# Reordered first step and first pair, with half of the h batches issued from ScalarE's queue

## What was changed

The four first x blocks go on the sync queue in the order in which they are needed, where ScalarE's queue had two of them; one warm-up matmul goes; the adapter gather for quad 3 moves from the sync queue to GpSimd. In step 0 and 1 a second tile `t_f_odd` alternates with `t_f`, the banks of the adapter products are dealt out anew, and the lists of ScalarE and VectorE are reordered. In stage two the sync queue takes the loads of the first pair in another order, ScalarE issues the even h batches from number 6 on, and the conversions of Wd (`WDT3`), of the last step and of h batch 1 stand earlier in the lists.

```diff
-AD_SLOT_AFTER = ((4, 5, 6, 6), (1, 2, 4, 5))
+AD_SLOT_AFTER = ((4, 5, 6, 6), (2, 3, 4, 5), (1, 2, 4, 5))   # pairs 0, 1, 2 and later
-SPINS = 7
+SPINS = 6
+        t_f_odd = at("t_f_odd", 207360, [QR, 2, QT])
-        T_BANKS = [RT, RA[1], RT, RB[1]]
+        T_BANKS = [RT, RA[1], RB[1], RT]
+        def t_tile(i):
+            return t_f_odd if i < QUADS and i % 2 else t_f
...
@@ sync
             sp.dma_start(xst[B11][:, :], xg[0, :, B11]).then_inc(x_in[B11], 16)
-            sp.dma_start(xst[B12][:, :], xg[0, :, B12]).then_inc(x_in[B12], 16)
+            for k in (B21, B12, B22):
+                sp.dma_start(xst[k][:, :], xg[0, :, k]).then_inc(x_in[k], 16)
...
             gather_a_first(2)
-            gather_a_first(3)
...
+            load_h(1)
             load_n4()
-            load_h(1)
             load_wd21()
             load_h(2)
             load_h(3)
+            load_h(4)
             load_wdt3()
-            load_h(4)
             load_h(5)
             load_wd22()
-            load_h(6)
             store_odd(STEPS - 1)
             for n in range(3, PAIRS * PRODUCTS):
                 p, i = divmod(n, PRODUCTS)
-                if n + 4 < PAIRS * PRODUCTS:
+                if n + 4 < PAIRS * PRODUCTS and n % 2:
                     load_h(n + 4)
...
@@ gpsimd
             gather_a(0, 1)
+            gather_a(0, 3)
...
@@ scalar
-            act.dma_start(xst[B21][:, :], xg[0, :, B21]).then_inc(x_in[B21], 16)
-            act.dma_start(xst[B22][:, :], xg[0, :, B22]).then_inc(x_in[B22], 16)
...
             def copy_p1(s):
                 act.wait_ge(p1_done, s + 1)
                 if s == 1:
-                    act.wait_ge(t_masked, QUADS)
+                    act.wait_ge(t_masked, 3)
...
+            def load_h_even(n):
+                p, i = divmod(n, PRODUCTS)
+                act.wait_ge(h_lo_done, n - 3)
+                act.wait_ge(h_stored[i], 16 * KC * (p // PPG + 1))
+                act.dma_start(h_raw[n % 4][:, :, :], h_dram[p, i]).then_inc(h_in[n % 4], 16)
...
             t_hi(0, 2)
+            copy_p1(1)
+            t_hi(0, 3)
             bq_rest(0, 1)
             w_hi_sum(1, 1)
-            t_hi(0, 3)
-            copy_p1(1)
             keep_p5_first()
             silu_1(0)
             keep_u2(1)
+            x_first(NT4)
             silu_2(0)
             copy_u3(1)
-            x_first(NT4)
...
             silu_1(s)
+            h_hi(1)
+            silu_2(s)
             wd_hi(WDN4)
             ad_hi(0, 2)
-            silu_2(s)
             for n in range(PAIRS * PRODUCTS):
...
-                if n == 0:
-                    h_hi(1)
                 if n + 2 < PAIRS * PRODUCTS:
                     h_hi(n + 2)
+                if n >= 2 and n % 2 == 0 and n + 4 < PAIRS * PRODUCTS:
+                    load_h_even(n + 4)
+                if n == 2:
+                    wd_hi(WDT3)
...
-                if n == 3:
-                    wd_hi(WDT3)
...
@@ vector
             t_mask(0, 0)
+            t_mask(0, 1)
             x_add(0, 0, None)
             t_lo(0, 0)
-            t_mask(0, 1)
             for k in range(4):
                 w_add(1, k)
             t_lo(0, 1)
             w_lo_raw(1)
             bq_lo(0, 0)
+            t_mask(0, 2)
             x_first(T1)
-            t_mask(0, 2)
+            t_mask(0, 3)
             w_lo_sum(1, 0)
+            t_lo(0, 2)
             x_first(T2)
-            t_lo(0, 2)
-            t_mask(0, 3)
+            t_lo(0, 3)
             bq_lo(0, 1)
             x_first(T3)
-            t_lo(0, 3)
             w_lo_sum(1, 1)
+            x_add(0, 3, None)
             keep_c22_first()
+            x_first(NT4)
             make_h1(0)
-            x_add(0, 3, None)
             make_h2(0)
-            x_first(NT4)
...
             make_c22(s)
             make_c12(s)
+            h_lo(1)
+            make_h2(s)
+            make_h1(s)
             wd_lo(WDN4)
...
-                if n == 0:
-                    h_lo(1)
-                    make_h2(STEPS - 1)
-                    make_h1(STEPS - 1)
+                if n == 5:
+                    td_add(0, 0)
+                    td_mask(0, 0)
                 if n + 2 < PAIRS * PRODUCTS:
                     h_lo(n + 2)
+                if n == 2:
+                    wd_lo(WDT3)
...
-                if n == 3:
-                    wd_lo(WDT3)
...
@@ tensor, lora_a
-                if g or q == 2:
-                    pe.wait_ge(t_masked, i - 1 if g == 0 else i)
+                if g or q == 3:
+                    pe.wait_ge(t_masked, i if g else 1)
```

More of the change, by code:

```diff
@@ L666, in t_hi @@
                 t, c, side = t_st[g % 2], slice((1 - h) * P, (2 - h) * P), slice(h * P, (h + 1) * P)
-                hi(t[0:64, pair, 2 * h, :, :], t_f[:, :, :]).then_inc(t_hi_done, 1)
-                hi(t[64:96, pair, 2 * h, :, :], t_f[32:64, :, :])
-                hi(t[64 * h:64 * h + 32, pair, 1, :, side], t_f[0:32, :, c]).then_inc(t_rest_done, 1)
+                hi(t[0:64, pair, 2 * h, :, :], t_tile(i)[:, :, :]).then_inc(t_hi_done, 1)
+                hi(t[64:96, pair, 2 * h, :, :], t_tile(i)[32:64, :, :])
+                hi(t[64 * h:64 * h + 32, pair, 1, :, side], t_tile(i)[0:32, :, c]).then_inc(t_rest_done, 1)
             def copy_p1(s):
@@ L926, in _ @@
                     for part in range(4):
-                        if i == AD_SLOT_AFTER[p > 0][part]:
+                        if i == AD_SLOT_AFTER[min(p, 2)][part]:
                             ad_hi(p + 1, part)
@@ L1005, in t_mask @@
                 dve.wait_ge(t_done, i + 1)
-                if i:
-                    dve.wait_ge(t_lo_done, 2 * i)
-                    dve.wait_ge(t_rest_done, i)
+                before = i - 1 if i < QUADS else i
+                if before > 0:
+                    dve.wait_ge(t_lo_done, 2 * before)
+                    dve.wait_ge(t_rest_done, before)
                 bank = T_BANKS[q] if g == 0 else RT
@@ L1011, in t_mask @@
                     rows = slice(u * QR, (u + 1) * QR)
-                    m = dve.tensor_tensor(t_f[:, u, :].rearrange("p (b t) -> p b t", t=SEQ),
+                    m = dve.tensor_tensor(t_tile(i)[:, u, :].rearrange("p (b t) -> p b t", t=SEQ),
                                           bank[rows, 0:QT].rearrange("p (b t) -> p b t", t=SEQ),
@@ L1021, in t_lo @@
                 dve.wait_ge(t_hi_done, i + 1)
-                lo(t[96:P, pair, 2 * h, :, :], t_f[32:64, :, :], t[32:64, pair, 2 * h, :, :]).then_inc(t_lo_done, 1)
-                lo(t[64 * h + 32:64 * h + 64, pair, 1, :, side], t_f[0:32, :, c], t[0:32, pair, 2 * h, :, c])\
+                lo(t[96:P, pair, 2 * h, :, :], t_tile(i)[32:64, :, :], t[32:64, pair, 2 * h, :, :]).then_inc(t_lo_done, 1)
+                lo(t[64 * h + 32:64 * h + 64, pair, 1, :, side], t_tile(i)[0:32, :, c], t[0:32, pair, 2 * h, :, c])\
                     .then_inc(t_lo_done, 1)
@@ L1399, in _ @@
                 if i == 5:
-                    td_add(p, 0)
-                    td_mask(p, 0)
+                    if p:
+                        td_add(p, 0)
+                        td_mask(p, 0)
                     td_lo(p, 0)
@@ L1422, in _ @@
                     make_y(p - 1, 1)
-                if i == AD_SLOT_AFTER[p > 0][1] and more:
+                if i == AD_SLOT_AFTER[min(p, 2)][1] and more:
                     make_ad_diff(p + 1)
@@ L1476, in lora_a @@
                                   src[:, n], start=k == 0, stop=k == KT - 1)
-                if i == 3:
+                if i == 2:
                     m = pe.matmul(bank[:, QT:D], w_hi[0][:, 0:P], xo_hi[0][:, 0:QT], start=False, stop=True,
```

## What the kernel has to compute

```python
gate = x @ Wg + (x @ Ag[idx]) @ Bg[idx]
up   = x @ Wu + (x @ Au[idx]) @ Bu[idx]
h    = silu(gate) * up
x    = x + h @ Wd + (h @ Ad[idx]) @ Bd[idx]
x    = x + einsum('bct,bcd->bdt', x, W1[idx])
```

## Where the time went without the edit

| what | before |
|---|---|
| median of 3 runs | 1152.94 us (1149.47 to 1153.05) |
| the profiled execution's own time | 1152.06 us |
| its span in the trace | 1150.3 us |
| PE busy | 1128.6 us (98%) |
| DVE, ACT, POOL busy | 898.8, 731.1, 468.7 us |
| PE busy, span 60 to 715 us | 655.00 of 655.00 us |
| PE busy, span 830 to 1130 us | 300.00 of 300.00 us |
| PE busy, 30 to 40 us; granted clock | 7.05 of 10 us; 0.83 |
| DVE busy, 40 to 60 us | 18.05 of 20 us |
| PE busy, 780 to 785 us; granted clock | 2.63 of 5 us; 0.87 |
| PE busy, 785 to 790 us; granted clock | 4.78 of 5 us; 0.79 |
| mean DMA share, 755 to 780 us | 1.03 to 1.09, at 355 to 385 GB/s |

### Its profile

One profiled execution on the slowest core, in us unless ns is written; L12 is line 12 of the kernel. 1 busy time (PEld: TensorE's weight loads), 2 busy tenths in 40 slices (PEclk: granted clock), 3 DMA queues, 4 the chain that ended last, 5 costly groups with the idle time before them and its releaser, 6 DMA issues.

```text
span 1150.3 us, 19648 instructions
## 1 busy us (share of the span) xinstructions
PE 1128.6 (98%) x6491; PEld 1004.9 (87%) x6491; DVE 898.8 (78%) x1535; ACT 731.1 (64%) x1159; POOL 468.7 (41%) x542
## 2 busy tenths in 40 slices
PE   8799999999999999999999999988999999999998
PEld 7688888888888888888888888888999999999998
DVE  7878878878888888788788888877777677777775
ACT  6766867866777776777687677755444444444443
POOL 7344234235322345324224323326545544555450
PEclk9999999999999999999999999999999999999999
DMA  8396566587665489656569767697787778777772
GB/s 272 111 305 186 165 195 200 181 274 213 193 202 183 119 275 320 191 171 208 177 188 342 231 217 225 192 321 271 279 255 241 246 236 268 245 240 248 256 245 74
DMA packets 190630, 257.72 MB, mean 224 GB/s; under 512 B 18914, under 2 KB 145554, under 8 KB 190402
## 3 DMA queue, kind: packets, MB, share of 16 engines
q1 hardware_dynamic: 158448, 167.10, 45.9%
q0 software_dynamic: 31792, 88.33, 24.3%
q10 hardware_dynamic: 290, 1.05, 0.2%
HBM read 186.15 MB, written 70.25 MB: 223 GB/s over the span
## 4 chain that ended last, share of the span: by engine, by line
PE 93%; DVE 2%; DMA 2%; issue 1%; ACT 1%; SPq 0%; POOL 0%; POOLq 0%; DVEq 0%; ACTq 0%
PE ps L1448 18%; PE ps L1449 17%; PE ps L1450 17%; PE ps L1626 9%; PE ps L1628 9%; PE ps L1627 9%; PE ps L1457 8%; PE ps L1475 3%; DMA h_raw<-h_dram 1%; PE ps L1639 1%; PE ps L1647 1%; PE ps L1648 1%; PE ps L1649 1%; DMA xst<-xg 1%; DVE hl L937 0%
## 5 line engine op out<-in xcount | busy, mean ns | idle before, releaser
L553 POOL DMA_INDIRECT bq_raw<-b,b_rows x192 | 223.9, 1166 | 423.7 <-PE ps L1457 374.4
L1448 PE MATMUL ps<-xo_hi,w_hi 128*128 128x512 f32 x882 | 350.3, 397 | 6.1 <-ACT ps L679 3.0
L1449 PE MATMUL ps<-xo_lo,w_hi 128*128 128x512 f32 x882 | 346.4, 393 | 0.0
L1450 PE MATMUL ps<-xo_hi,w_lo 128*128 128x512 f32 x882 | 344.6, 391 | 0.0
L1448 PEld LDWEIGHTS ps<-xo_hi,w_hi 128*128 128x128 f32 x882 | 166.9, 189 | 41.5 <-ACT ps L679 5.0
L1450 PEld LDWEIGHTS ps<-xo_hi,w_lo 128*128 128x128 f32 x882 | 166.0, 188 | 36.8
L1449 PEld LDWEIGHTS ps<-xo_lo,w_hi 128*128 128x128 f32 x882 | 166.8, 189 | 26.4
L612 ACT ACTIVATE hh<-h_raw 128x1024 fp32r<-128x1024 f32 x112 | 118.0, 1053 | 101.4 <-PE ps L1628 68.8
L937 DVE TENSOR_TENSOR hl<-h_raw,hh 128x1024 fp32r<-128x1024 f32 x112 | 137.1, 1224 | 54.9 <-ACT hh L612 50.4
L1457 PEld LDWEIGHTS ps<-t_st,bq 128*128 128x128 f32 x768 | 117.1, 189 | 15.5
L1457 PE MATMUL ps<-t_st,bq 128*128 128x256 f32 x768 | 121.9, 281 | 0.0
(11 more groups left out here) (190 smaller groups left out, 2491.6 us busy)
## 6 DMA issues: line engine op xcount, KB each, us to landing
h_raw<-h_dram SPq DMA_DIRECT2D x112, 512.0 KB
h_dram<-hs SPq DMA_DIRECT2D x128, 256.0 KB
raw<-packed SPq DMA_DIRECT2D x58, 512.0 KB
h_dram<-h_f SPq DMA_DIRECT2D x96, 256.0 KB
xs<-x POOLq DMA_DIRECT2D x16, 512.0 KB, 5.9
y_out_dram<-xs POOLq DMA_DIRECT2D x30, 256.0 KB, 3.9
xst<-xg SPq DMA_DIRECT2D x14, 512.0 KB, 8.5
bq_raw<-b,b_rows POOLq DMA_INDIRECT x192
```

The source lines that it names most:

```text
L553: pool.indirect_dma_start(bq_raw[n % 2][:, pair, part, :, :].rearrange("r k c -> r (k c)"), None, b_table[piece_of(g, k)], bass.IndirectOf ...
L1448: pe.matmul(bank, st[0], mv[0], start=start and kk == 0, stop=False, skip_group_check=True)
L1449: pe.matmul(bank, st[0], mv[1], start=False, stop=False, skip_group_check=True)
L1450: m = pe.matmul(bank, st[1], mv[0], start=False, stop=kk == 1, skip_group_check=True)
```

## Timing with the edit

The edit hardly moved the run time (-0.40%).

| what | before | after |
|---|---|---|
| median of 13 runs each | 1151.41 us (1148.30 to 1153.41) | 1146.48 us (1144.01 to 1149.47) |
| ratio | | 0.9960, 95% interval 0.9948 to 0.9972 |
| the profiled execution's own time | 1152.06 us | 1148.52 us |
| its span | 1150.3 us | 1146.9 us |
| PE busy | 1128.6 us | 1126.5 us |

The kernel is faster by 0.40% (0.28 to 0.52%), about 4.6 us; 8.5 us were forecast. In these two executions the whole difference is there before stage two begins, and stage two takes as long as before.

A forecast was written before the change was run, and what follows sets the result against it. TensorE, busy 1128.6 of 1150.3 us, was taken to set the time, so only its waits could shrink: 3.5 us at the start plus 5 us in stage two's first pair, 1152.9 - 8.5 = 1144.4 us, range 1138.5 to 1150.

The forecast's parts named there:

- Where the change can win: Whole kernel: TensorE has no gap from 60 to 715 and 830 to 1130 us, so only its waits elsewhere can shrink.
- The start, forecast 3.5 us: Start of the kernel: TensorE's waits of 2.0 us for weights and 3.0 us for the first product's copy shrink, 3.5 us in all.
- Earlier first weights: Start: with the x blocks in one queue, the first weights and x land earlier, by an estimated 1 us.
- Most of the 3.0 us: Start: TensorE's wait for the first product's copy mostly goes, as the copy needs three masks and precedes the fourth split.
- VectorE, named as the next limit: Start: VectorE, busy 18.05 us between 40 and 60 us, keeps its work, so part of the gain returns as later waits.
- The reduced clock behind the wait: Start: the reduced clock (0.83) behind TensorE's 3.0 us wait for the copy should mostly go with that wait.
- The first pair, forecast 5 us: First pair of stage two: TensorE's waits of 3.1, 2.9 and 2.0 us shrink and an adapter wait is cut, together 5 us.
- The term for WDT3: First pair of stage two: batch 4 ahead of WDT3 and WDT3 converted two batches' work earlier save 3 to 4 of 8.0 us.
- The clock term: First pair of stage two: about 1 us of slow clock behind TensorE's waits should go.
- The adapter rows: Stage two: the wait for adapter rows at 802.04 us, now one slot later, cost TensorE under 2 us; counted as 1.
- The way to the other side: First pair of stage two: ScalarE held 3.08 us per even batch, three batches, costing some 9 us: 1153.5 or more; slower 0.08.

## Review

### Why the prediction was right on the whole and wrong in its sizes

The main cause of the measured gain of 4.6 us (0.28 to 0.52% of the time) is the start of the kernel. With the changed start alone the kernel took 1147.11 us against 1151.09, 4.1 us less by the ratio (2.6 to 5.5); the new lists of the first two steps alone gave 3.1 us (1.8 to 4.4), and an estimated half or more of that is TensorE's clock, which was halved less often. The first pair of stage two is the smaller part by these numbers, though the intervals overlap: alone it gave 3.0 us (1.5 to 4.5), and in the changed kernel, beside the start, what is left for it is 0.5 us by one measurement of the whole (4.6 us) and 2.0 us by the other (6.1 us).

The time forecast, 1144.4 us, came out 2.1 us below the measured median of 1146.48. That is nearer than the parts deserve, and in part luck: the gain of 8.5 us was 3.6 us too large against the 4.9 us between the medians, but it was taken off a base of 1152.9 us, the median of 3 runs, which was 1.5 us above the median of 13.

- **Where the change can win: right.** TensorE had no idle time between 60 and 740 us before or after, so only the start and the first pairs could move.
- **The start, forecast 3.5 us: the size was right (4.1 us), the way there only in part, so the match is partly luck.** Earlier first weights were to be worth 1 us. They did come earlier, the first product at 7.43 us instead of 8.66, but with the x loads alone no gain is shown (ratio 1.0002, 0.9987 to 1.0017, so up to 1.5 us isn't excluded): TensorE ran into the same 2.9 us wait for the copy of the first product. With the time lost to the reduced clock taken off, ScalarE's SiLU of `u2_s` in step 1 begins at 48.5 to 49.2 us in four traces with the old start (one of them with its wait filled), at 47.9 with the loads alone, 48.3 with the lists alone, and 46.7 to 47.4 in four traces with both. So some of the early start lives on behind the wait, and the two together bring most.
- **"Most of the 3.0 us" should go: half right.** The wait went, and VectorE, named as the next limit, gave back more than reckoned: the waits of that stretch add up to 6.14 us before and 5.05 us after.
- **The reduced clock behind the wait: seen, and its price is an estimate.** The granted clock fell to half (1.2 GHz) behind the waits for the copy of 2.95 and 3.50 us in two traces of the old kernel and of 2.88 us in one with the x loads alone, and cost 1.7 us each time; in a trace with the old start it stayed at 1.00 behind 2.8 us. Of three traces with the old start and four with the whole new one, the latter reach the SiLU of `u2_s` 3.2 us earlier on average (47.89 us against 51.05): about 1.7 us at full clock and 1.4 us by the clock. The mean granted clock of every run says the same of more executions: over the whole kernel the one before lost an estimated 4.6 to 5.4 us on average, the one with the new lists alone 2.8, with the whole new start alone 2.7, and the changed kernel 2.6 and 1.9. Of the 2.6 us between the mean times with and without the lists, 1.6 to 2.3 us is then the clock. With the wait filled by useless matmuls, and nothing else changed, the kernel gained 0.9 us (from 2.3 faster to 0.3 slower) and lost 3.9 us to the clock instead of 5.4 (1.3 us to either side): the same direction, and not clear of noise by itself. The Trainium skill's page "TensorE: Matmul & The Clock Gate", section "HAM oscillation — how this bites in real kernels", says that idle gaps of TensorE bring the half clock back. These traces agree in part: each fall in the start stood behind a wait, but the length of the wait didn't decide alone, as waits of 1.4 and 1.8 us had a fall behind them and waits of 2.1 and 2.8 us in other executions had none.
- **The first pair, forecast 5 us: this step failed by its size; alone it gave 3.0 us.** Its parts were 3 to 4 us from the earlier WDT3, 1 us of slow clock, and 1 us from the adapter rows. Idle time of TensorE from 740 to 860 us, with one adapter wait at 901 us, fell from 8.2 us (mean of six traces with the old order) to 6.8 us (four with the new), 1.4 us in all.
  - The term for WDT3 was far too large: without the waits for adapter rows the idle time fell by little more than 0.5 us. WDT3 was converted 3.6 us earlier in the first trace after, counted from the start of stage two (in ScalarE's list it passed one batch and an adapter step, not two batches). But the wait behind it is 3.1 or 3.2 us in three traces of the old order and 1.6 us in the other three, and 1.2, 1.5, 2.9 and 3.5 us in the four of the new. The sum that ends this wait stands in VectorE's list, now behind the low parts of WDT3 and of the next batch, and ScalarE stood 1.0 and 2.1 us for the transfer of WDT3 in two traces of the changed kernel.
  - How the first batches land weighs as much as their order. The transfers ran at a share of 1.01 to 1.10 from 755 to 780 us in the first trace after, as before, and where batch 3 was converted 9 us after stage two's start and not 6 to 7, stage two lasted about 2.4 us longer with either order.
  - The clock term came to nothing: 1.7 us or more were lost to it in the first pairs in every trace, changed or not.
  - The adapter rows gave about what was forecast, 0.9 us less wait on average: TensorE's wait behind them was 1.3 to 2.0 us in all six traces with the old stage two, and in the four with the new one 1.26 us for a later pair, 1.57 us at 901 us, and twice none (with 0.2 us or less left in the old place).
- **The way to the other side** was that ScalarE would be held 3.08 us by each issue. Its issues in the first pairs took 0.33 to 0.35 us, and the kernel with all batches back on the sync queue measured 0.9944 of before, the one with two queues 0.9960 and 0.9947. The second queue neither costs nor gives anything that can be shown. The Trainium skill's page "DMA: Bandwidth & Descriptors", section "Issuing engines are not separate DMA queues", says that transfers interleave on the same DMA engines whoever starts them, so that a second issuing engine saves only time of issue; the runs agree within their intervals.

Open: whether the two halves add up (4.1 and 3.0 us alone, 4.6 and 6.1 us together, all with intervals of 1.4 us or more to either side). With the estimated loss to the clock taken off, the start alone is worth 1.9 us and stage two alone 2.6 us, but the whole in its 19 runs 2.4 us (0.7 to 1.1 us to either side of each), which points to halves that take from each other. A late landing of batch 3 was seen in three of four traces with the whole new start and in none of six others, which would take some of the start's gain back in stage two; so few traces don't show that the start causes it. How the gain of the first pair splits between load order, earlier WDT3 and adapter slots was not tried.

### What to carry to other kernels

A wait that stands in one engine's list is worth what is left when the next engine's results are late too: here 2.95 us of waiting gave 1.1 us. Little of an early start shows while a later wait catches it: change the two together. Where one execution's trace can differ from the next by 4 us with the same code, compare parts by repeated runs, and traces by marks with the clock's share taken out; a wait that is shorter in one trace after can be as short in another trace before.

### What the runs showed of the hardware

- The granted clock dropped to half for a stretch behind some waits of TensorE, at a cost of about 1.7 us each, and in the start not in every execution of the same code. Behind the first wait it fell after 1.4, 1.5 and 2.0 us, and not after 1.5, 1.7 and 2.1 us; behind the wait for the copy it fell after 2.88, 2.95 and 3.50 us and not after 2.8 us; in one trace of the changed kernel it fell behind 1.8 us.
- At DMA shares of 1.01 to 1.10, single issues on the sync queue took up to 3.16 us in the first trace of the changed kernel, where the issues on ScalarE's queue took 0.33 to 0.35 us, one of them during an issue of 3.03 us on the sync queue. In the other traces the longest on the sync queue took 3.08 us (the kernel before) to 5.56 us (x loads alone).
- The same stage two code took 390.89 us in one execution and 387.35 us in another, with 8.3 and 4.9 us of idle TensorE in its first pairs, as h batch 3 was converted 8.9 or 6.9 us after its start, at DMA shares of 0.97 to 1.10 in both.
